# Moving layer-norm, projection and sampled-convolution work between slots in an eight-core image kernel

### What is the reference?

```python
x = x + L0(gn(x)); x = x + L1(gn(x)); x = x + L2(gn(x)); x = x + L3(gn(x))   # x: (8, 32, 128, 128)

def L0(x):
    q = depthwise3x3(conv1x1(x, q_w)); k, v = split(depthwise7x7(conv1x1(x, kv_w)))
    out = unpatchify(ifft2(fft2(patches8x8(q)) * fft2(patches8x8(k))).real)
    out = (out - mean_c(out)) / sqrt(var_c(out) + 1e-5) * ln_w + ln_b   # over the channels
    return conv1x1(out * v, proj_w) + proj_b

def L1(x):
    f = gelu(conv3x3(x, conv_w, conv_b))
    o = gelu(conv3x3(f, ddct_w, ddct_b)) + f
    d = depthwise3x3(o, dct_w, stride=8, dilation=2) + dct_b    # reads o at few columns only
    o = resize_bilinear(block_iddct(d), (128, 128))
    w = sigmoid(conv1x1(relu(conv3x3(x, w1_w, w1_b)), w3_w, w3_b))
    return conv3x3(o * w, after_w, after_b)
```

### What does the change do?

Six things. (1) At the start two more dummy matmuls of keep_warm, and the second half of the q table is loaded ahead of the weights. (2) GpSimd adds the projection's bias to the last two chunks of x before it gates the first half. (3) TensorE projects blocks 2 and 3 of the first half after the last patch_conv step (number 15), and not between steps 13 and 14; the second half's inverses 0 and 1 keep their places around step 13, and add_x(0) and add_x(1) stand behind its inverses 2 and 3. (4) VectorE takes norms of blocks 0 and 1 of the second half between the products 12 to 15, and the statistics of the added projections later. (5) The buffer between transposition and projection has three slots, not two. (6) In layer 1 chunk 2 of w1 comes between the two parts of ddct, behind the wait for the shifted copies that the second part reads; the other chunks follow in their order, and VectorE takes them in the same order.

```diff
@@
 PHASES = 7
+W1_ORDER = (2, 0, 1, 3, 4, 5, 6, 7)
+def relu_done(n):
+    return 1 + W1_ORDER.index(n)
 FIRST_PHASE = 3, 0
...
@@
-        assert LAYER0["xn"][1] >= CN + 2 * BANK
-        zv = region(LAYER0["xn"][0] + CN, 2 * BANK).rearrange("p (s n) -> p s n", s=2)
+        ZV = 3
+        assert LAYER0["xn"][1] >= CN + ZV * BANK
+        zv = region(LAYER0["xn"][0] + CN, ZV * BANK).rearrange("p (s n) -> p s n", s=ZV)
...
@@
             sp.dma_start(xs[:, 0:HALO * W], bands_in[:, 0:HALO * W]).then_inc(raw_above, 16)
+            sp.dma_start(region(at, N_QTOEP // 2), qtoep_in[:, at:]).then_inc(qtoep_rest, 16)
             sp.dma_start(data[:, :], data_in).then_inc(data_land, 16)
-            sp.dma_start(region(at, N_QTOEP // 2), qtoep_in[:, at:]).then_inc(qtoep_rest, 16)
             sp.dma_start(xs[:, (HALO + GR) * W:], bands_in[:, (HALO + GR) * W:]).then_inc(raw_below, 16)
...
@@
                 pe.wait_ge(zv_ready, LB * half + b + 1)
-                rows = zv[:, b % 2, :].rearrange("p (j s r x) -> p r s j x", j=JB, s=4, r=BLK)
+                rows = zv[:, (LB * half + b) % ZV, :].rearrange("p (j s r x) -> p r s j x", j=JB, s=4, r=BLK)
                 for g in range(BLK):
...
@@
             pe.wait_ge(tk_zero, 1)
-            keep_warm(GNB, 9)
+            keep_warm(GNB, 11)
             group_norm(0)
...
@@
                 patch_conv(n)
-            for bs in ((0, 1), (2, 3)):
-                for b in bs:
-                    transposes(0, b)
-                if bs[0] == 2:
-                    inverse_late(0)
-                patch_conv(3 * STEPS - 1 + bs[0])
-                for b in bs:
-                    project(0, b)
-                if bs[0] == 2:
-                    inverse_late(1)
-                patch_conv(3 * STEPS + bs[0])
+            for b in range(2):
+                transposes(0, b)
+            patch_conv(3 * STEPS - 1)
+            for b in range(2):
+                project(0, b)
+            patch_conv(3 * STEPS)
+            for b in range(2, LB):
+                transposes(0, b)
+            inverse_late(0)
+            patch_conv(3 * STEPS + 1)
+            inverse_late(1)
+            patch_conv(3 * STEPS + 2)
             patch_conv(4 * STEPS - 1)
+            for b in range(2, LB):
+                project(0, b)
+            for b in range(2, LB):
+                inverse_late(b)
             for b in range(2):
                 add_x(b)
-            for b in range(2, LB):
-                inverse_late(b)
             pe.wait_ge(cen_ready, 2 * LB)
...
@@
                 wait_hid(0, 4 * e + 3)
+                if e == 1:
+                    conv3x3(W1_ORDER[0], cw["w1"], nin).then_inc(w1_full, 1)
...
@@
                 last.then_inc(ddct_full, 1)
-            for n in range(CH):
+            for n in W1_ORDER[1:]:
                 if n < 2:
...
                     pe.wait_ge(samp_ready, 1)
-                    pe.wait_ge(relu_ev, 1)
+                    pe.wait_ge(relu_ev, relu_done(0))
                     for h in range(2):
...
@@
                     for m in range(4):
-                        pe.wait_ge(relu_ev, m + 2)
+                        pe.wait_ge(relu_ev, relu_done(m + 1))
                         nc.tensor.matmul(ps[:, m + 1, :], dtv[:, m // 2, :], up[:, (m % 2) * BANK:(m % 2 + 1) * BANK],
...
             for n in range(CH):
-                pe.wait_ge(relu_ev, max(n + 1, 1))
+                pe.wait_ge(relu_ev, relu_done(n))
                 if 1 <= n <= 4:
...
@@
             def transposed(half, b):
-                act.wait_ge(zt_full, LB * half + b + 1)
-                if b >= 2:
-                    act.wait_ge(proj_full, LB * half + b - 1)
-                nc.scalar.activation(zv[:, b % 2, :], ps[:, b, :], ACT.Copy).then_inc(zv_ready, 1)
+                n = LB * half + b
+                act.wait_ge(zt_full, n + 1)
+                if n >= ZV:
+                    act.wait_ge(proj_full, n - ZV + 1)
+                nc.scalar.activation(zv[:, n % ZV, :], ps[:, b, :], ACT.Copy).then_inc(zv_ready, 1)
...
@@
             patch_conv(2 * STEPS + 2)
-            for bs in ((0, 1), (2, 3)):
-                for b in bs:
-                    transposed(0, b)
-                patch_conv(3 * STEPS - 1 + bs[0])
-                if bs[0] == 2:
-                    squares(1, 0)
-                patch_conv(3 * STEPS + bs[0])
+            for b in range(2):
+                transposed(0, b)
+            patch_conv(3 * STEPS - 1)
+            patch_conv(3 * STEPS)
+            for b in range(2, LB):
+                transposed(0, b)
+            squares(1, 0)
+            patch_conv(3 * STEPS + 1)
+            deviations(1, 0)
             squares(1, 1)
-            deviations(1, 0)
+            patch_conv(3 * STEPS + 2)
+            deviations(1, 1)
             patch_conv(4 * STEPS - 1)
-            deviations(1, 1)
             for b in range(2, LB):
...
@@
+            def projected_stats(b):
+                dve.wait_ge(x0_add, b + 1)
+                nc.vector.bn_stats(stats[:, b, :], x_bank(0, b)).then_inc(gn_chunk, 1)
             def add_projection(b):
...
                                         ).then_inc(x0_add, 1)
-                dve.wait_ge(x0_add, b + 1)
-                nc.vector.bn_stats(stats[:, b, :], part).then_inc(gn_chunk, 1)
...
@@
             add_projection(1)
+            projected_stats(0)
+            projected_stats(1)
             product(3 * STEPS)
             center(1, 0)
+            variance(1, 0)
             product(3 * STEPS + 1)
-            add_projection(2)
-            variance(1, 0)
-            product(3 * STEPS + 2)
-            add_projection(3)
             center(1, 1)
...
             variance(1, 1)
+            product(3 * STEPS + 2)
+            scale(1, 1)
             product(3 * STEPS + 3)
-            scale(1, 1)
+            add_projection(2)
+            add_projection(3)
             for b in range(2, LB):
...
                 scale(1, b)
+            for b in range(2, LB):
+                projected_stats(b)
             for b in range(LB):
...
@@
             nc.vector.memset(samp[:, 0, :, :, 0], 0.0).then_inc(samp_ready, 1)
-            for n in range(CH):
-                dve.wait_ge(w1_full, n + 1)
-                if n == 0:
+            for at, n in enumerate(W1_ORDER):
+                dve.wait_ge(w1_full, at + 1)
+                if at == 0:
                     dve.wait_ge(samp_ready, 1)
...
                                         ).then_inc(relu_ev, 1)
-                if n < EXPERTS - CH:
-                    sum_experts(CH + n)
-                elif n < EXPERTS - CH + 2:
-                    band_experts(n - (EXPERTS - CH))
+                if at < EXPERTS - CH:
+                    sum_experts(CH + at)
+                elif at < EXPERTS - CH + 2:
+                    band_experts(at - (EXPERTS - CH))
                 if n == 4:
...
@@
             affine(2 * STEPS - 1)
+            for n in range(CH - 2, CH):
+                bias_x(n)
             for b in range(LB):
...
                 affine(n)
-            for n in range(CH - 2, CH):
-                bias_x(n)
             affine(3 * STEPS)
...
```

### What did one profiled run look like?

The page is one execution under the profiler, slowest core; times in us unless marked ns, Lnnn a source line. Parts: engine busy times, 40 slices in busy tenths (PEclk is TensorE's granted clock), DMA queues, the critical chain, the costliest instruction groups (busy, mean ns, idle before and its releaser), DMA issues.

```text
span 329.8 us, 9656 instructions; the slowest of 8 cores (325.5 to 329.8 us)
## 1 busy us (share of the span) xinstructions
PE 308.3 (93%) x4240; PEld 200.2 (61%) x4240; DVE 182.6 (55%) x339; ACT 137.1 (42%) x252; POOL 109.8 (33%) x148
## 2 busy tenths in 40 slices
PE   8699989999998997699997999999999999999996
PEld 3489989899687885176884343334433445434443
DVE  2640562010488176869312933985899799830355
ACT  1147237565577535258435024400586400585100
POOL 2190077554334644629100005000540275630000
PEclk9969999999999999799999999999999999999999
DMA  7999303751741003800541000740015400044233
GB/s 170 298 323 295 110 2 99 173 144 36 175 118 31 4 4 101 237 2 2 123 93 29 3 0 0 165 101 2 2 33 134 100 0 2 2 93 106 66 129 127
DMA packets 11208, 29.95 MB, mean 91 GB/s; under 512 B 1856, under 2 KB 3392, under 8 KB 10592
## 3 DMA queue, kind: packets, MB, share of 16 engines
q1 hardware_dynamic: 11120, 29.22, 33.3%
q0 software_dynamic: 48, 0.13, 0.1%
HBM read 12.92 MB, written 2.10 MB: 46 GB/s over the span
## 4 chain that ended last, share of the span: by engine, by line
PE 79%; DVE 5%; DMA 5%; POOL 3%; issue 3%; ACT 2%; SPq 2%; DVEq 0%; POOLq 0%
PE ps L704 38%; PE ps L626 9%; PE ps L719 6%; PE ps L586 6%; PE ps L597 4%; PE ps L635 3%; DMA arena<-q_toeplitz 3%; PE ps L643 3%; PE ps L561 2%; DMA arena<-arena 1%; PE ps L546 1%; PE ps L831 1%; PE ps L870 1%; POOL xs L1526 1%; SPq L449 1%
## 5 line engine op out<-in xcount | busy, mean ns | idle before, releaser
L704 PE MATMUL ps<-arena 128*32 128x512 f32 (+3 forms) x840 | 84.2, 556 | 0.6 <-DMA arena<-arena 0.5
L704 PEld LDWEIGHTS ps<-arena 128*32 128x32 f32 x840 | 34.4, 108 | 48.9 <-issue 46.0
L704 PE MATMUL ps<-arena,l3w 128*32 128x512 f32 (+3 forms) x432 | 41.7, 546 | 0.2 <-DVE arena L1157 0.2
L915 ACT ACTIVATE arena<-xs,small 128x512 f32<-128x512 f32 (+2 forms) x27 | 18.1, 755 | 45.6 <-DVE small L1147 45.6
L626 PE MATMUL ps<-arena,tk 128*64 128x64 f32 x512 | 33.1, 223 | 3.6 <-issue 2.0
L626 PEld LDWEIGHTS ps<-arena,tk 128*64 128x64 f32 x512 | 31.3, 138 | 5.3 <-issue 4.6
L704 PEld LDWEIGHTS ps<-arena,l3w 128*32 128x32 f32 x432 | 19.4, 108 | 22.9 <-issue 22.3
L626 PE MATMUL ps<-arena,tv 128*64 128x64 f32 x512 | 33.2, 223 | 0.0
L626 PEld LDWEIGHTS ps<-arena,tv 128*64 128x64 f32 x512 | 31.3, 138 | 1.1 <-issue 1.1
L944 ACT ACTIVATE arena<-ps 64x512 f32<-64x512 f32 x32 | 18.9, 590 | 31.1 <-PE ps L626 30.7
L1177 DVE TENSOR_TENSOR arena<-ps,arena 128x512 f32<-128x512 f32 x16 | 11.0, 687 | 34.7 <-ACT arena L944 34.7
(11 more groups left out here) (144 smaller groups left out, 497.4 us busy)
## 6 DMA issues: line engine op xcount, KB each, us to landing
arena<-arena SPq DMA_DIRECT2D x48, 132.0 KB, 2.4
arena<-arena SPq DMA_DIRECT2D x10, 288.0 KB, 5.0
arena<-arena SPq DMA_DIRECT2D x10, 287.0 KB, 5.4
arena<-k_toeplitz SPq DMA_DIRECT2D x1, 2048.0 KB, 16.8
tv<-v_table SPq DMA_DIRECT2D x2, 1024.0 KB, 21.2
xs<-x_rows SPq DMA_DIRECT2D x8, 256.0 KB, 3.3
arena<-arena SPq DMA_DIRECT2D x16, 119.0 KB, 2.3
out<-xs SPq DMA_DIRECT2D x3, 512.0 KB, 2.7
```

Source lines behind the costliest of these rows:

```text
L704: last = nc.tensor.matmul(ps[C * r:C * (r + 1), n if bank is None else bank, W * q.start:W * q.stop], w[:, r, dx, :], buf[:, q0 + q.start: ...
L915: nc.scalar.activation(nin[0][:, q0:q1, LEFT:LEFT + W], xq[:, q0:q1, :], ACT.Identity, bias=nmr, scale=rstd).then_inc(nin_a, 1)
```

### What were the times without the change?

| | us |
|---|---|
| median of 3 runs (lowest, highest) | 330.29 (328.26, 330.47) |
| profiled execution, its time | 331.58 |
| profiled execution, span of the slowest core (core 0) | 329.8 |
| spans of the other cores | 325.5 to 327.7 |
| busy TensorE / VectorE / ScalarE / GpSimd | 308.3 / 182.6 / 137.1 / 109.8 |
| share of TensorE in the chain that ended last | 79% |
| granted TensorE clock of core 0, mean | 0.984 |
| the same at 11.0 to 14.0, 14.0 to 17.7, 17.7 to 21.3, 21.3 to 24.5, 24.5 to 28.0 us | 1.00, 0.76, 0.50, 0.78, 1.00 |
| the same at 128 to 132, 132 to 134, 134 to 136, 136 to 138 us | 0.99, 0.50, 0.66, 1.00 |
| longest idle times of TensorE | 2.51, 2.24, 1.89, 1.52 |

### Faster or slower?

New time over old: 0.9887, so faster.

The changed kernel takes 326.12 us (median of 4 runs, 325.21 to 326.50) beside 329.68 us (median of 4 runs) for the kernel before on the same chip: a ratio of 0.9887, with a 95% interval of 0.9857 to 0.9917. Ratios throughout leave out executions in which one half of the chip ran slowly at a lower clock (372.59 and 374.12 us, for example), medians do not. The profiled execution took 326.47 us, with a span of 324.5 us on its slowest core, which is core 3 now (321.3 to 322.3 us on five others, 323.2 on core 2, 323.3 on core 0).

What follows compares the result with a forecast made beforehand. TensorE was taken to set the pace, so only its waits and slow stretches could be won: 330.3 - 2.5 (start) - 4.7 (end of layer 0) + 0.5 (layer 1) = 323.6, put at 324.0, 8 times in 10 between 321.0 and 327.2.

Steps and rivals of the forecast that it cites:

- 0.8 us for the wait: Start: loading the second half of the q table earlier ends TensorE's wait of 0.77 us for its DMA, 0.8 us gained.
- 1.7 for the clock: Start: two more dummy matmuls shorten the idle time and keep the clock, gaining 1.2 us there and 0.5 in the windows.
- The end of layer 0: Behind the last step: moved projections fill TensorE's idle time; inverses start earlier at full clock, 4.5 us gained.
- 0.2 more for the third slot: Third buffer slot between transposition and projection: perhaps 0.2 us gained.
- 3.2 us earlier: End of layer 0: with the last product ending near 128.0, the inverses start near 128.8, 3.2 us earlier.
- the gate in its sum: End of layer 0: block 1's norm waits for GpSimd's gate, so the product ends near 128.0, added projections near 129.4.
- at the full clock: End of layer 0: the two inverses, 3.57 us at half the clock, run at full clock and 1.5 us shorter.
- a loss of 0.5 us: Layer 1: the moved w1 chunk hides nothing, VectorE's sampled sums start later and TensorE waits for them, 0.5 us lost.

### Why was the prediction right in direction and too large in size?

The forecast was 324.0 us (321.0 to 327.2), 6.3 us less than 330.3. Measured was 326.12 us, 3.6 us less than 329.68 (ratio 0.9887, 0.9857 to 0.9917): inside the range, with a gain of about half the forecast.

**The main cause of the gain** is that TensorE waits less in two places, each worth about 2 us. At the start it no longer waits for the second half of the q table. At the end of layer 0 the last patch_conv step ends 2.7 us earlier, because VectorE no longer stands 4.5 us waiting for a bias and because 1.95 us of projections were moved behind that step; 0.3 of it is lost again in a longer wait ahead of the inverses. The start alone (the second half of the q table loaded ahead of the weights, two more dummy matmuls) on the old kernel took 328.48 us beside 330.69; everything but the start took 327.29 beside 330.69. These times are too coarse to add up (2.2 and 3.4 us, where both together gave 3.6); TensorE's end in the median core moved by 1.7 and 2.4 us, and by 4.7 with both. In the traces (medians over eight cores) the windows begin at 17.68 us and not 19.64, and the stretch from the first half's first transposes to layer 1 takes 42.18 us and not 44.88. From layer 1's first matmul on the two kernels run alike to 0.1 us in the median core.

**The start: the size was right for a core that had lost its clock, and only half of the cores had.** The forecast took 0.8 us for the wait and 1.7 for the clock. The wait between the two halves was 0.5 to 1.4 us on six cores, and it went. The clock was the error (1.2 us in the table and 0.5 in the windows behind it): the second half of the table took 3.74 us on core 0 before, but 1.99 on cores 2, 3, 5 and 7, where nothing could be won. In the median core the gain was 2.0. Core 3, which had kept its clock before, lost it after the change: its table took 5.39 us, core 0's 3.92, after idle times of 1.58 us and none. With nine dummy matmuls and the earlier load the windows began at 17.81 us, so the load brought nearly all of the gain in the median core; the two dummy matmuls made the low clock rarer (4 of 40 cores, 10 of 24 with nine, over the eight kernels profiled).

**The end of layer 0: the forecast was 4.5 us and 0.2 more for the third slot; 2.7 came.** It was to come in two terms. First, the inverses of the second half's blocks 2 and 3 were to start 3.2 us earlier. The last step did end 2.7 us earlier, for which the moved projections (1.95 us) and the vanished wait of 0.6 us ahead of the second half's first inverse nearly account. But the idle time ahead of the inverses grew from 2.2 to 2.6 us, so these started only 2.4 us earlier. The last product ended late. On core 3 after the change, VectorE's timeline and then GpSimd's:

```profile
121.39 0.68 DVE L1194 TENSOR_TENSOR arena<-ps,arena 128x512 f32<-128x512 f32 x1
121.99 0.24 DVE L1215 RECIPROCAL small<-small 128x16 f32<-128x16 f32 x1
124.16 1.67 DVE L1219 TENSOR_TENSOR arena<-arena,small 128x512 f32<-128x512 f32 x1 [1.93 <-POOL arena L1538]
125.76 0.68 DVE L1194 TENSOR_TENSOR arena<-ps,arena 128x512 f32<-128x512 f32 x1
126.36 1.27 DVE L1232 TENSOR_TENSOR xs<-ps,xs 128x512 f32<-128x512 f32 x2
...
121.47 0.70 POOL L1530 TENSOR_TENSOR arena<-arena,data 128x256 f32<-128x256 f32 x1 [1.39 <-ACT arena L962]
122.12 0.69 POOL L1531 TENSOR_TENSOR arena<-arena,data 128x256 f32<-128x256 f32 x1
122.77 1.30 POOL L1538 TENSOR_TENSOR arena<-arena 128x512 f32<-128x512 f32 x1
124.00 1.29 POOL L1544 TENSOR_TENSOR arena<-arena 128x512 f32<-128x512 f32 x1
```

VectorE's list puts the scaling of block 1 (L1219) ahead of the last product (L1194 at 125.76). The scaling waits 1.93 us for GpSimd's gate (L1538), and then takes 1.67 us where the same scaling takes 0.69 alone, because GpSimd's next operation began 0.16 us before it and ran to 125.29; from there to the scaling's end are 0.54 us. The Trainium skill, page "SBUF — State Buffer", section "SBUF: two separate sides", says that the two engines share a pair of SBUF ports under an exclusive lock, for VectorE operations with two SBUF inputs against a GpSimd operation that reads SBUF, and that the later one blocks; the trace agrees, with 1.67 against 0.69 us. The forecast had the gate in its sum, but as a short delay and without the lock: it had the inverses 2.9 us after the start of the moved projections (125.9 to 128.8), and on core 3 it was 4.6 (122.62 to 127.18), 1.7 us more. With the last product and the two added projections put ahead of that scaling, and nothing else, the kernel took 323.87 us (ratio 0.9803, 0.9775 to 0.9832), and the inverses began 2.6 us earlier. This shows where the missing time was; how much of it is the wait for the gate and how much the stretched scaling was not tried apart.

Second, the inverses were to run at the full clock, 1.5 us shorter (the forecast took 4.5 for this and the 3.2 together, which add up to 4.7). That was read from core 0. On cores 3, 4, 6 and 7 the same idle time of 2.23 to 2.25 us ahead of them left the clock at 1.00 and they took 1.94 us, so there was nothing to win; and since an idle time of 2.3 to 2.6 us is left after the change, 5 of 8 cores still ran them slowly. On the median core this term brought nothing (7.40 us from the inverses to the transposes before, 7.44 after). With the product put first there was no idle time, and all eight cores took 1.95 to 2.02 us. The third slot was not tried alone; behind the second half's first transposes, where it could act, layer 0 took 10.1 us in the median core and 10.2 before.

**The earlier bias was left out.** The forecast has no term for it. In the old kernel VectorE waits for GpSimd's bias ahead of the first two added projections, and TensorE's first inverse of the second half waits for these. Core 0 of the old kernel:

```profile
114.67 0.69 DVE L1211 TENSOR_TENSOR xs<-ps,xs 128x512 f32<-128x512 f32 x1 [4.52 <-POOL xs L1526]
115.52 1.08 PE L643 MATMUL ps<-arena,const 128*64 128x512 f32 x4 [0.60 <-DVE xs L1211]
```

The added projections stand ahead of four products in VectorE's list, and hold up all of them. With the bias late again in the changed kernel the time was 327.50 us (ratio 0.9924, 0.9901 to 0.9946, which overlaps with that of the changed kernel), and the stretch from the first half's first transposes to layer 1 took 44.62 us, where it is 42.18 in the changed kernel and 44.88 in the old one. So without the earlier bias the rest of the reordering brought 0.3 us of the 2.7; on a core that kept its clock it was 0.8 (43.47 against 44.26), as the longer idle time ahead of the inverses (3.6 us) left 7 of 8 cores slow there, where 4 were before. What the earlier bias would bring alone was not measured.

**Layer 1: a loss of 0.5 us was forecast, none came.** That the w1 chunk stands behind the wait for the shifted copies and hides nothing was right: 1.89 us of wait before and after. That the later sampled sums would make TensorE wait was wrong, by a narrow margin: VectorE finished what TensorE needs at 188.69 us (188.21 and 0.48 on core 3), and TensorE came to it at 188.88. With the old order of w1 the same margin was 2.1 us, so the sums did come later, but not too late: from ddct to the products that need them TensorE took 23.47 us with the old order, against 23.45.

**A gain that was not forecast.** TensorE's halt in step 9, which the profile lays on nothing that it shows, shrank from 1.2 to 1.5 us to 0.7 or less on seven of eight cores, which is the 0.8 us that the steps took less in the median core. See the last section.

**From cores to the metric.** The sum rested on core 0, the slowest of the profiled execution, which had lost its clock at both places; its TensorE ended 3.0 us behind the median core (326.68 against 323.68). After the change core 3 ended 2.3 us behind (321.31 against 319.00). So the slowest core moved by 5.4 us in the profiled executions, the median core by 4.7, and the measured time by 3.6. The slowest core does not explain the difference: its span lay on average 2.0 us above that of the median core in the four executions of the changed kernel, and 2.0 us in 26 of the old kernel that ran beside the experiments. The interval of the ratio goes from 2.7 to 4.7 us, and within it the question stays open.

### What carries over to other kernels?

When an engine's fixed list holds the one operation that another engine waits for, put it ahead of everything that waits for a third engine: here one product behind a scaling gated by GpSimd cost 2.4 us of the stretch to layer 1. The same list had two additions that waited 4.5 us for a bias ahead of four products. Price a slow clock over all cores and not from the slowest, since only some of them have it to give back. Before counting on a chunk of work to fill a wait, look on which side of the wait it is issued.

### What did the runs show of the hardware?

**A halt of TensorE that hangs on its place in the instruction stream.** In the middle of step 9, some 56 us after the first patch_conv step begins, TensorE stands still with no wait that the profile shows. With 9 dummy matmuls at the start it was 1.20 to 1.77 us on all 24 cores of three kernels (the old kernel, all but the start, and the changed one with nine). With 11 it was 0.7 us or less on 34 of 40 cores of five kernels, and 1.3 to 1.9 on the other 6. The earlier load does not remove it: the changed kernel keeps that load in the run with nine, and the halt is back.

The traces show two things about the reason. The halt, however short, stands ahead of the same record in all 64 traces, TensorE's 1351st matmul, whether 18 or 22 records of dummy matmuls come first. And the DMA queue that the page names "instruction" moves a packet of 16384 bytes shortly before:

```profile
q8 instruction: 33, 0.54, 0.7%
```

TensorE goes on 2.3 to 2.8 us after the start of that packet in all 64 traces. Where the halt was 1.2 us or more (30 cores) the packet started 54.5 to 55.0 us after the first step, and where it was 0.7 or less (34 cores) at 53.4 to 54.2. This fits a TensorE that waits for its own instructions to arrive. Shown is the timing, not the cause: no run moved that packet on purpose, and why it starts later with 9 dummy matmuls stays open.

Core 3 in the old kernel, and in the changed one:

```profile
99.05 0.22 PE L626 MATMUL ps<-arena,tk 128*64 128x64 f32 x1 [1.47 <-issue]
```

```profile
97.91 0.22 PE L635 MATMUL ps<-arena,tk 128*64 128x64 f32 x1 [0.68 <-issue]
```

**The same idle time costs the clock on one core and not on another.** Ahead of the inverses of the second half's blocks 2 and 3 in the old kernel TensorE idled 2.23 to 2.25 us on every core; the clock fell on four (2.67 to 3.57 us for the inverses) and stayed on four (1.94 us). Core 3 of the old kernel is one of the latter:

```profile
130.82 1.94 PE L643 MATMUL ps<-arena,const 128*64 128x512 f32 x8 [2.24 <-DVE arena L1177]
```

The Trainium skill, page "TensorE: Matmul & The Clock Gate", section "What's actually happening", says that the gate follows recent activity and that its watch runs freely, not from the kernel's start. The cores here agree with that, as the same idle time ended differently; what set the four apart was not tested.
